# Layer-1 first pass: 13 scans of two whole PSUM banks in place of 16 scans of 802 scores

## The diff under test

In layer 1 the 1601 keys are no longer cut into four overlapping chunks of 401. For each pair jq the keys 0 to 1023 make one scan of two whole banks (512 and 512). The keys 1024 to 1535 of two successive jq make one scan, one jq in each bank. The last 65 keys of all eight jq make one scan, four jq in each bank. That is 8 + 4 + 1 = 13 scans a group. Scans that hold several jq write their maxima as separate columns of `m_two`, which has three columns per jq instead of two. The buffer of a scan alternates by the scan's running number `n`, since 13 is odd, and `LEAD` in layer 1 is 13 + 10 instead of 16 + 12. Layer 0 keeps its scans.

```diff
-        self.PARTS = 1 if L0 else 2
-        self.W = -(-n // (2 * self.PARTS))
-        chunks = 2 * self.PARTS
-        self.STARTS = [min(self.FIRST + i * (self.W if L0 else self.W - 1), self.LAST - self.W) for i in range(chunks)]
-        self.NS = 4 * QB * self.PARTS
+        jqs = 4 * QB
+        if L0:
+            w = -(-n // 2)
+            edges = [(self.FIRST, w), (self.LAST - w, w)]
+            self.SCANS = [[[(jq, *edges[0])], [(jq, *edges[1])]] for jq in range(jqs)]
+            self.LARGEST = 1
+        else:
+            first = [[[(jq, 0, 512)], [(jq, 512, 512)]] for jq in range(jqs)]
+            second = [[[(jq, 1024, 512)], [(jq + 1, 1024, 512)]] for jq in range(0, jqs, 2)]
+            ends = [[(jq, 1536, n - 1536) for jq in range(i, i + jqs // 2)] for i in (0, jqs // 2)]
+            self.SCANS = [scan for u in range(jqs // 2) for scan in (first[2 * u], first[2 * u + 1], second[u])] + [ends]
+            self.LARGEST = 3
+        self.NS = len(self.SCANS)
         self.MSTEPS = 3
-        self.LEAD = self.NS + (8 if L0 else 12)
+        self.LEAD = self.NS + (8 if L0 else 10)
...
-        m_two = sb("m_two", [P, 2, NJ, 2], F32)
+        m_two = sb("m_two", [P, 2, NJ, fast.LARGEST], F32)
...
-                    jq, part = divmod(k, fast.PARTS)
-                    j, qb = divmod(jq, QB)
-                    for i in range(2):
-                        k0 = fast.STARTS[2 * part + i]
+                    for i, parts in enumerate(fast.SCANS[k]):
                         r0, r1 = (0, EXTRA + 1) if L0 else (64 * i, 64 * i + COMBOS * D)
-                        mm = nc.tensor.matmul(max_psum[:, k % 2, i, 0:fast.W], queries[slot][r0:r1, j, qb * P:(qb + 1) * P],
-                                              keys[slot][r0:r1, j % KH, k0:k0 + fast.W], start=True, stop=True)
+                        at = 0
+                        for jq, k0, keys_n in parts:
+                            j, qb = divmod(jq, QB)
+                            mm = nc.tensor.matmul(max_psum[:, n % 2, i, at:at + keys_n], queries[slot][r0:r1, j, qb * P:(qb + 1) * P],
+                                                  keys[slot][r0:r1, j % KH, k0:k0 + keys_n], start=True, stop=True)
+                            at += keys_n
                     mm.then_inc(first_full, 1)
...
-                    jq, part = divmod(k, fast.PARTS)
-                    dve.tensor_reduce(m_two[:, G % 2, jq, part:part + 1], max_psum[:, k % 2, :, 0:fast.W], AX.XY, ALU.max).then_inc(first_free, 1)
+                    parts = fast.SCANS[k][0]
+                    jq, k0, keys_n = parts[0]
+                    buf = max_psum[:, n % 2, :, 0:len(parts) * keys_n]
+                    if fast.SCANS[k][1][0][0] == jq:
+                        at = 0
+                        ins = dve.tensor_reduce(m_two[:, G % 2, jq, at:at + 1], buf, AX.XY, ALU.max)
+                    else:
+                        at = 1 if len(parts) == 1 else 2
+                        largest_of = m_two[:, G % 2, jq:jq + 2 * len(parts), at].rearrange("p (i j) -> p i j", i=2)
+                        ins = dve.tensor_reduce(largest_of.unsqueeze(3), buf.rearrange("p i (j k) -> p i j k", k=keys_n), AX.X, ALU.max)
+                    ins.then_inc(first_free, 1)
```

More of the change, by code:

```diff
@@ L467, in __init__ @@
         self.ROWS = [P if L0 or kb < self.NKB - 1 else n - kb * P for kb in range(self.NKB)]
-        self.PARTS = 1 if L0 else 2
-        self.W = -(-n // (2 * self.PARTS))
-        chunks = 2 * self.PARTS
-        self.STARTS = [min(self.FIRST + i * (self.W if L0 else self.W - 1), self.LAST - self.W) for i in range(chunks)]
-        assert all(b <= a + self.W for a, b in zip(self.STARTS, self.STARTS[1:]))
-        self.NS = 4 * QB * self.PARTS
+        jqs = 4 * QB
[11 more added lines that the diff above has]
+        self.NS = len(self.SCANS)
+        assert self.NG * self.NS % 2 == 0
         self.MSTEPS = 3
-        self.LEAD = self.NS + (8 if L0 else 12)
+        self.LEAD = self.NS + (8 if L0 else 10)
         self.NP = 10 if L0 else 18
```

## The computation

```python
# layer 1, per batch of 8: hidden_state (256, 256), encoder_hidden_state (1601, 256)
q = (hidden_state @ Wq + bq).reshape(b, l, KVH, GROUPS, HD).transpose(0, 2, 3, 1, 4)
k = (encoder_hidden_state @ Wk + bk).reshape(b, s, KVH, HD).transpose(0, 2, 1, 3)
v = (encoder_hidden_state @ Wv + bv).reshape(b, s, KVH, HD).transpose(0, 2, 1, 3)
scores = jnp.einsum('bkgld,bksd->bkgls', q, k) * scale + mask    # (8, 8, 4, 256, 1601)
attn = jax.nn.softmax(scores, axis=-1)
out = jnp.einsum('bkgls,bksd->bkgld', attn, v)
...
```

## Where the time went without the edit

| What | Before |
|---|---|
| Time, median of 3 runs | 1931.71 us (1931.42 to 1931.84) |
| The profiled execution: its own time, its span | 1935.8 us, 1934.1 us |
| VectorE (DVE) busy | 1470.9 us (76%) |
| ScalarE (ACT) busy | 1251.0 us (65%) |
| TensorE (PE) busy, matmuls | 1639.1 us (85%) |
| Scans, line 1291 (both layers) | 1280 instructions, 1172.1 us busy, 180.0 us idle before them |

### One profiled run, no edit

The page is one execution under the profiler, slowest core; times in us unless marked ns, Lnnn a source line. Parts: engine busy times, 40 slices in busy tenths (PEclk is TensorE's granted clock), DMA queues, the critical chain, the costliest instruction groups (busy, mean ns, idle before and its releaser), DMA issues. The chain is left out here.

```text
span 1934.1 us, 39480 instructions
## 1 busy us (share of the span) xinstructions
PE 1639.1 (85%) x14756; PEld 745.7 (39%) x14756; DVE 1470.9 (76%) x1966; ACT 1251.0 (65%) x1856; POOL 244.4 (13%) x598
## 2 busy tenths in 40 slices
PE   6998599999857987179999999999999999999975
PEld 5665244444434654023333333333333333333324
DVE  3776567766536653489999999999999999999928
ACT  2333176666716651058888888888888888888870
POOL 2444211111141000100000000000000000000004
PEclk9999599999978998579999999999999999999997
DMA  5998455555342221312222222221222222222103
GB/s 161 273 297 231 98 111 108 111 111 111 76 146 70 101 84 33 95 28 39 40 40 40 40 40 40 39 40 38 40 40 40 39 40 39 40 39 40 30 15 96
DMA packets 231845, 151.89 MB, mean 79 GB/s; under 512 B 159749, under 2 KB 205317, under 8 KB 231638
## 3 DMA queue, kind: packets, MB, share of 16 engines
q1 hardware_dynamic: 225366, 133.21, 29.3%
q0 software_dynamic: 6272, 16.00, 2.7%
HBM read 106.21 MB, written 38.70 MB: 75 GB/s over the span
## 5 line engine op out<-in xcount | busy, mean ns | idle before, releaser
L1291 DVE TENSOR_REDUCE a_m_two<-a_psum 128x1 f32<-128x802 f32 (+1 forms) x1280 | 1172.1, 967 | 180.0 <-PE a_psum L1035 168.0
L1178 ACT ACTIVATE a_probs<-a_psum 128x1024 f32<-128x1024 f32 (+2 forms) x1376 | 1042.4, 806 | 273.4 <-PE a_psum L1072 175.9
L1035 PE MATMUL a_psum<-a_keys,a_queries 48*128 48x401 bf16 (+1 forms) x2560 | 491.6, 341 | 154.1 <-DVE a_m_two L1291 99.0
L1084 PE MATMUL a_psum<-a_probs,a_values 128*32 128x256 f32 (+1 forms) x8192 | 557.2, 387 | 0.1
L1072 PE MATMUL a_psum<-a_queries,a_keys 50*128 50x512 bf16 (+1 forms) x1664 | 406.0, 381 | 25.2 <-ACT a_probs L1178 22.0
L1035 PEld LDWEIGHTS a_psum<-a_keys,a_queries 48*128 48x128 bf16 (+1 forms) x2560 | 137.8, 94 | 514.2 <-DVE a_m_two L1291 262.9
L1084 PEld LDWEIGHTS a_psum<-a_probs,a_values 128*32 128x32 f32 (+1 forms) x8192 | 210.9, 109 | 241.5 <-issue 152.4
L1072 PEld LDWEIGHTS a_psum<-a_queries,a_keys 50*128 50x128 bf16 (+1 forms) x1664 | 112.2, 95 | 127.4 <-ACT a_probs L1178 83.6
L1068 PE MATMUL a_psum<-a_queries,a_keys 99*128 99x256 bf16 x768 | 125.8, 277 | 13.9 <-DMA a_queries<-mrows 7.5
L860 POOL COPY a_values<-a_values_in 128x104 f32<-128x104 f32 (+1 forms) x96 | 33.3, 347 | 817.3 <-PE a_psum L1084 789.5
L253 PE MATMUL proj_psum<-proj_w_v,proj_hT 128*128 128x64 f32 (+2 forms) x480 | 95.7, 344 | 0.0
(11 more groups left out here) (122 smaller groups left out, 915.9 us busy)
## 6 DMA issues: line engine op xcount, KB each, us to landing
a_keys<-kp SPq DMA_DIRECT2D x768, 26.0 KB
proj_hT<-in_ctxT SPq DMA_DIRECT2D x16, 800.5 KB, 9.1
mid_mask<-in_mask SPq DMA_DIRECT2D x16, 800.5 KB, 4.3
kp<-proj_pc_k SPq DMA_DIRECT2D x32, 288.0 KB, 4.6
a_keys<-kp SPq DMA_DIRECT2D x32, 288.0 KB
v<-proj_vals POOLq DMA_DIRECT2D x8, 768.0 KB, 4.9
a_keys<-kp SPq DMA_DIRECT2D x32, 192.0 KB
a_queries<-qp SPq DMA_DIRECT2D x32, 192.0 KB
```

What stands on the lines that cost most here:

```text
L1035: mm = nc.tensor.matmul(max_psum[:, k % 2, i, 0:fast.W], queries[slot][r0:r1, j, qb * P:(qb + 1) * P], keys[slot][r0:r1, j % KH, k0:k0 + f ...
L1084: mm = nc.tensor.matmul(out_psum[32 * j:32 * j + 32, :], values[G % 2][0:rows, fast.FIRST // P + kb, j % KH, :], probs_ring[0:rows, 2 * kb ...
L1178: nc.scalar.activation(probs_ring[0:rows, halves[0]:halves[-1] + 1, :], buf[0:rows, 0:len(halves), :], ACT.Exp).then_inc(probs_ready, 1)
L1291: dve.tensor_reduce(m_two[:, G % 2, jq, part:part + 1], max_psum[:, k % 2, :, 0:fast.W], AX.XY, ALU.max).then_inc(first_free, 1)
```

## Forecast, written ahead of the run

The prediction took VectorE's scans to bound the first pass of layer 1. About 20 us less scanning and some 8 us less idle time were to give 1904 us, with 1884 to 1925 us as the range.

## On the chip

New time over old: 1.0053, so slower.

| What | Before | After |
|---|---|---|
| Time, median of 6 runs each | 1931.47 us (1926.98 to 1931.84) | 1940.47 us (1936.03 to 1944.55) |
| Ratio after to before | | 1.0053, 95% interval 1.0035 to 1.0070 |
| The profiled execution: its own time, its span | 1935.8 us, 1934.1 us | 1943.51 us, 1941.8 us |
| VectorE busy, whole span | 1470.9 us | 1456.0 us |
| ScalarE busy, whole span | 1251.0 us | 1250.9 us |

The account below looks back on a forecast made before the run.

Parts of the forecast that it names:

- VectorE sets the pace: First pass of layer 1: 1024 scans keep VectorE busy 955.1 us, with only 85.7 us idle before them.
- three fixed parts: Layer 1, each group: the fixed part of three scans is removed, about 0.10 us each.
- a little idle time: VectorE's waits in layer 1: 0.1 to 0.2 us less a group on balance, some 8 us.
- The saving of scan time: VectorE in layer 1: 14.92 us of scanning a group becomes 14.6 us, 0.32 us less, 20 us over the layer.
- TensorE waits for VectorE more than twice as long as the reverse, so it can absorb this: Waits of 145.8 against 56.0 us in 800 us: TensorE can absorb most of the short scan's matmuls and uneven gaps.
- The short scan: Thirteenth scan of a group: needs eight short matmuls with eight weight loads and leaves only 0.64 us in hand.
- The way to the other side: TensorE's irregular in-order stream makes VectorE wait 0.5 us more a group, for about 1944 us; chance of slower 0.13.

## Afterwards

### Why the prediction was wrong

**The main cause.** The kernel became 9 us slower because, after the change, VectorE is no longer what a group of layer 1 waits for: a loop through TensorE and ScalarE is, and the change made that loop longer by 0.58 us a group. With VectorE's scans cut to 64 scores of each bank (its busy time falls from 14.79 to 4.29 us a group) the changed kernel still takes 16.46 us a group, against 16.47 us with whole scans. The same cut in the kernel before gives 15.88 us a group, against 16.29 us. Of the 0.58 us between 15.88 and 16.46, taken back one after the other with the scans cut, 0.33 us come from the first-pass matmuls having 512 columns in place of 401, and 0.25 us from one pair of them that the new spacing puts between a burst of products and the transposition of the maxima; with both undone, and the scans cut, the changed kernel's period is 15.88 us as well. What VectorE added to the loop before, 0.41 us a group, is all but gone after the change (0.01 us); whether by the lighter scans or because the longer loop hides them, no run separates. 0.41 us won and 0.58 us lost leave 0.17 us a group, 11 us over 64 groups, of which 9 us show in the time.

**The loop.** TensorE works in program order. Behind each of the seven bursts of products in a group stand first-pass matmuls, at one of them with the transposition of the maxima as well, and then a fill. The fills have two buffers, so ScalarE has at most two in hand, runs dry during the burst, and can't start again before that fill; TensorE in turn can't fill further until ScalarE has read a buffer. What stands between burst and fill is paid for, whether VectorE needs it soon or not: when one stretch from burst to fill became 0.21 us shorter by a change of order (1.48 to 1.27 us), the group became 0.22 us shorter (16.47 to 16.25 us).

**"VectorE sets the pace", read from its high busy share and its small idle time.** This step failed. VectorE was busy for 15.01 of 16.29 us, but ScalarE (13.53 us a group) and TensorE were locked in a loop that needs 15.88 us without any help from VectorE. Two engines at 83 and 90% that wait for each other in turn were nearly as slow as a third at 92%. Cutting most of the scanning from the kernel before was worth 38 us in all, some 11 us of that in the lead-in ahead of the first exponential. In the steady state even that won only 0.41 us a group, 26 us over the layer, and the forecast asked for 27 us from three fixed parts and a little idle time.

**The saving of scan time, put at 0.32 us a group.** The right kind, and off in size: VectorE's busy time fell by 0.22 us a group (15.01 to 14.79). The fixed part of a scan was put at 0.10 us, from busy time that includes the unoverlapped end of each scan ahead of a wait. Without waits, in the lead-in, 17 scans of 802 take 15.39 us before the change, so that one follows another by 0.900 us; after it two scans of 1024 take 2.35 us, 1.22 us for one and 1.13 us from one to the next:

```profile
808.83 15.39 DVE L1291 TENSOR_REDUCE a_m_two<-a_psum 128x1 f32<-128x802 f32 x17 [2.72 <-PE a_psum L1035]
...
805.38 2.35 DVE L1308 TENSOR_REDUCE a_m_two<-a_psum 128x1 f32<-128x1024 f32 x2 [2.34 <-PE a_psum L1047]
```

That leaves about 0.06 us of fixed cost.

**"TensorE waits for VectorE more than twice as long as the reverse, so it can absorb this."** It couldn't. With 512-column pairs in the kernel before, and VectorE's work unchanged, the time went up by 23 us. After the change TensorE's matmuls wait for ScalarE instead. The fills and the first-pass matmuls from 1000 to 1800 us, before and then after the change (busy us, mean ns, idle before):

```profile
L1072 PE MATMUL a_psum<-a_queries,a_keys 50*128 50x512 bf16 x1179 | 298.2, 380 | 14.9 <-ACT a_probs L1178 14.9
L1035 PE MATMUL a_psum<-a_keys,a_queries 48*128 48x401 bf16 x1570 | 275.4, 337 | 61.6 <-DVE a_m_two L1291 61.6
...
L1085 PE MATMUL a_psum<-a_queries,a_keys 50*128 50x512 bf16 x1168 | 284.2, 381 | 64.9 <-ACT a_probs L1191 58.3
L1047 PE MATMUL a_psum<-a_keys,a_queries 48*128 48x512 bf16 x1166 | 238.6, 383 | 2.7
```

Before the change the fills waited 14.9 us for ScalarE and the first-pass matmuls 61.6 us for VectorE; after it the fills wait 64.9 us, 58.3 us of them for ScalarE, and the first-pass matmuls 2.7 us. The two have changed places, which is the change of the bound in one look.

**The cost of a wider pair.** It wasn't in the sum at all: the prediction put it at nothing and gave no reason. The columns of a group are nearly the same in number (12,832 before, 12,808 after), but a pair behind a burst lies in the chain as a whole: the fill behind it starts 0.23 us after it now (1415.52 to 1415.75 us) and 0.18 to 0.19 us before the change. Seven or eight such pairs at 0.04 to 0.05 us would make the 0.33 us, an estimate from these rows. Having thirteen pairs in place of sixteen gained the loop nothing: with scans cut, pairs of 401 columns and the transposition ahead it took 15.88 us with either number. The Trainium skill, page "TensorE: Matmul & The Clock Gate", section "Wait — 56ns, not 53.3ns?", has the start-to-start time of matmuls at N columns as N / 2.4 GHz plus about 2.5 ns; by that page 111 columns more are 46 ns, an estimate with which this trace agrees.

**The pair in place 9.** Sixteen scans over eighteen places left place 9, that of the transposition, without a pair; thirteen put one there, ahead of it. TensorE before the change, around that place:

```profile
1414.54 1.07 PE L1084 MATMUL a_psum<-a_probs,a_values 128*32 128x256 f32 x16
1415.42 0.22 PE L1041 MATMUL a_psum<-a_ident_b,a_m_pieces 128*16 128x128 bf16 x1
1415.57 0.34 PE L1035 MATMUL a_psum<-a_keys,a_queries 48*128 48x401 bf16 x2
1415.76 0.38 PE L1072 MATMUL a_psum<-a_queries,a_keys 50*128 50x512 bf16 x2
```

The transposition starts 0.88 us into the burst, the pair 0.15 us later, the fill 1.22 us after the burst's start. After the change it is burst, pair, transposition, fill, and 1.48 us: the pair starts 1.01 us into the burst, and the transposition 0.32 us after the pair, in place of the 0.22 us that a fill needs. Putting the transposition ahead of the pair, and nothing else, brought the changed kernel from 1940 to 1924.67 us, 0.23% faster than the kernel before (interval 0.13 to 0.33%). A gain is there once this is out of the way, a fifth of the one that was forecast: a group takes 16.25 us against 16.29 us before, as most of the 0.41 us that VectorE added is won and the 0.33 us for the width are still paid.

**The short scan.** The prediction named the scan of the last 65 keys as a danger, for its eight matmuls and weight loads and for leaving little in hand. Its eight matmuls take 0.30 us, and with width and place undone no cost of it is left.

**The way to the other side** was named as TensorE's irregular stream making VectorE wait longer, 0.5 us a group, for 1944 us. VectorE's idle time did grow, from 1.28 to 1.68 us a group, and the 1944 us lie close to the measured 1940 us. That is luck: the wait is an effect, as the period stays at 16.46 us when most of VectorE's work is taken away.

### What to carry to other kernels

A high busy share doesn't name the bound where several engines hand work around in a loop; before saving work on the busiest engine, follow the waits from burst to burst and ask which engine ended each, or cut that engine's work in a trial kernel and see how far the period falls. On an engine that works in program order every instruction between the end of a long burst and the work that another engine waits for lies on the path, as it did here, so fewer but longer pieces there can cost more than they save. When a count changes, look where an even spacing puts the pieces among the fixed ones: one pair on the wrong side of one small matmul was worth some 15 us.

### What the runs showed of the hardware

In these traces a matmul of another kind than the one ahead of it starts about 0.1 us later than one of the same kind. The first-pass pairs use 48 rows in one half of the array and 48 in the other, and a fill is of their kind; the products and the transposition use all 128 rows and few columns of weights. A fill starts 0.22 to 0.23 us after a pair of 512 columns; the transposition starts 0.32 us after the same pair (1418.58 to 1418.90), and 0.27 us after a pair of 401 columns (1414.27 to 1414.54 us in the changed kernel with narrow pairs and cut scans), so it follows the pair. Directly behind a burst the transposition starts 0.88 to 0.89 us after the burst's start, a pair only after 1.00 to 1.01 us. The weight loads (PEld) show where the time goes. After the change, behind a pair, for the transposition and then for a fill:

```profile
1402.11 0.39 PE L1047 MATMUL a_psum<-a_keys,a_queries 48*128 48x512 bf16 x2
...
1402.43 0.09 PEld L1054 LDWEIGHTS a_psum<-a_ident_b,a_m_pieces 128*16 128x16 bf16 x1 [0.23 <-ACT a_probs L1191]
1402.43 0.22 PE L1054 MATMUL a_psum<-a_ident_b,a_m_pieces 128*16 128x128 bf16 x1
...
1404.34 0.39 PE L1047 MATMUL a_psum<-a_keys,a_queries 48*128 48x512 bf16 x2
1404.35 0.10 PEld L1085 LDWEIGHTS a_psum<-a_queries,a_keys 50*128 50x128 bf16 x2
1404.57 0.38 PE L1085 MATMUL a_psum<-a_queries,a_keys 50*128 50x512 bf16 x2
```

The fill's weights are loaded while the pair still runs, 0.22 us ahead of its matmul; those of the transposition only as it starts, 0.32 us after the pair. The Trainium skill, page "TensorEngine Tiling (Array Packing)", section "Key Properties", says that a change of tiling mode drains TensorE. These rows fit that, if the two kinds are two tiling modes, which is read from their shapes; no run separates a drain from a weight load of 0.09 us that isn't hidden.

The granted clock of TensorE was 1.00 in the six steady groups of both kernels, which is its level of 2.4 GHz, so that it has no part in the difference of their periods.
